# A feed-forward block of sixteen units: the first computed with eight plain products, and ScalarE's, VectorE's, GpSimd's and SyncE's queues reordered around it

## What was changed

Unit 0 computes its hidden tiles with plain products (`first_unit` on TensorE, ScalarE and VectorE): 96 matmuls where the seven products have 84. Its combinations on VectorE are gone, and the operand sums of the pair are made during it, for unit 1. The buffers of several weight and operand parts move. SyncE stores x1 of the last batch ahead of the weight loads for unit 2. In every later unit `hadamard2` for the next unit stands ahead of the output products, GpSimd makes the low part of one hidden tile, between its weight parts, and the statistics and the normalisation of a tile stand earlier in VectorE's queue. The first step of the attention's V weight is also moved ahead of the first K tile. The diff is cut to its core.

```diff
         NP = 7
         AW, XW = HT * GH * 4, HT * S * 4
-        r_aw = [[r_w[QW] + 2 * AW * n for n in range(4)] + [r_q + 2 * AW * n for n in range(3)],
-                [r_w[OW] + 2 * AW * n for n in range(4)] + [r_xt, r_xt + 2 * AW, r_val]]
-        r_bx = [r_w[VW], r_w[VW] + 2 * XW, r_h, r_h + 2 * XW, r_s, r_w[KW], r_w[KW] + 2 * XW]
+        r_aw = [[r_w[VW] + 2 * AW * n for n in range(4)] + [r_q + 2 * AW * n for n in range(3)],
+                [r_w[OW] + 2 * AW * n for n in range(4)] + [r_val, r_xt, r_xt + 2 * AW]]
+        r_bx = [r_w[QW], r_w[QW] + 2 * XW, r_h, r_h + 2 * XW, r_s, r_w[KW], r_w[KW] + 2 * XW]
...
             load_gb(0)
             for u in range(UNITS):
                 q = prep_in(u)
-                if q is not None:
-                    load_f2(q)
-                    if q + 1 < UNITS - 1:
-                        load_f(q + 1, 0)
-                        load_f(q + 1, 1)
                 if u == 0:
+                    load_f2(1)
                     for t in range(TT):
                         store_x1(NB - 1, t)
+                if q is not None and q + 1 < UNITS - 1:
+                    load_f(q + 1, 0)
+                    load_f(q + 1, 1)
+                    load_f2(q + 1)
                 if u < TT:
...
             pe.wait_ge(had2_ready, 1)
-            hadamard2(0)
             for t in range(TT):
                 project_tile("o", NB - 1, t)
+                if t == 1:
+                    for i in range(2):
+                        wait_tr(("f2", 0, i))
+                    hadamard2(0)
+
+            def first_unit():
+                for j in range(2):
+                    for i in range(GB):
+                        n = 2 * j + i
+                        hs = slice(i * P, (i + 1) * P)
+                        for which in range(2):
+                            if n == 0:
+                                pe.wait_ge(ot_ready, NB * TT - 1 + which)
+                            elif which == 0:
+                                pe.wait_ge(gated, n)
+                            else:
+                                pe.wait_ge(multiplied, n)
+                            for kt in range(KT):
+                                half, k = kt // HT, kt % HT
+                                b_n = ((0, 1), (B12, 5))[j][half]
+                                if n == 0 and k == 0:
+                                    pe.wait_ge(a_lo, a_count(0, 2 * which + half))
+                                if i == 0 and which == 0 and k == 0:
+                                    pe.wait_ge(b_lo_dve, count(B_DVE, 0, b_n))
+                                a, x = 2 * which + half, b_slot(b_n)
+                                mm = three(bank[which][:, :], aw_hi[0][a][:, k, hs], aw_lo[0][a][:, k, hs],
+                                           bx_hi[x][:, k, :], bx_lo[x][:, k, :], kt == 0, kt == KT - 1)
+                            mm.then_inc(product_done, 1)
+                        if j == 0:
+                            transposes([("h2", 1, kt) for kt in range(2 * i, 2 * i + 2)], xh2_1)
+                    if j == 1:
+                        pe.wait_ge(st_mod, 2 * KT)
+                        hadamard2(1)
+                    outputs(0, j)
 
             def product(slot, n, i):
...
                 outputs(u, 1)
                 if transposed:
                     tile_transposes(u)
                 outputs(u, 0, last)
-                if more:
-                    hadamard2(q + 1)
...
                 elif n == 6:
                     act.wait_ge(f_tr, 2 * q + 2)
                 else:
-                    act.wait_ge(s_step, 4 * q + {3: 1, 4: 2, 2: 3, 5: 4}[n])
-                if q == 0 and n == 4:
-                    act.wait_ge(att_full, KT * NB)
-                if q == 1 and n == 4:
+                    act.wait_ge(s_step, 4 * (q - 1) + {3: 1, 4: 2, 2: 3, 5: 4}[n])
+                if q == 1 and n == 5:
                     for t in range(TT):
                         act.wait_ge(st_x1[t], 16 * NB)
...
             stage_modulate(0, range(2, KT))
-            operand_hi(0, 1)
-            weight_hi(0, 1)
-            stage_modulate(1, range(2))
-            weight2_raw_hi(0)
-            stage_modulate(1, range(2, KT))
+            operand_hi(0, 0)
+            weight_hi(0, 2)
             inverse_out(NB - 1, 0)
             for g in range(KT):
                 if g + 1 < KT:
                     inverse_out(NB - 1, g + 1)
                 to_hi(("a", NB - 1, g))
-            operand_hi(0, 3)
-            weight_hi(0, 2)
-            weight2_to_hi(0)
-            weight_hi(0, 3)
-            operand_hi(0, 2)
-            operand_hi(0, 4)
-            weight_hi(0, 4)
-            operand_hi(0, 5)
-            weight_hi(0, 5)
-            operand_hi(0, 6)
-            weight_hi(0, 6)
+                if g == 0:
+                    operand_hi(0, 1)
+                if g == 1:
+                    weight_hi(0, 3)
+                if g == 2:
+                    weight2_raw_hi(0)
+            weight2_to_hi(0, 0)
 
             def hidden_hi(u, j, i):
...
 
-                if u and prep_of(u) != prep_of(u - 1):
-                    weight2_to_hi(prep_of(u))
+                if prep_of(u) != prep_of(u - 1):
+                    weight2_to_hi(prep_of(u), u)
                 for i in range(GB):
-                    if u >= 1:
+                    if u == 1:
+                        act.wait_ge(hid_lo, 3 + i)
+                    else:
                         act.wait_ge(multiplied, after(HIDDEN, u - 1, (0, i)))
                     copy(i)
-                prepare(0, 1)
+                    if i == 0 and q is not None:
+                        weight2_raw_hi(q)
+                prepare(0, 1, 3, 4)
                 operands(0, 1)
                 silu_0(0)
...
 
-            for u in range(UNITS):
+            def first_unit():
+                for j in range(2):
+                    for i in range(GB):
+                        n = 2 * j + i
+                        act.wait_ge(product_done, 2 * n + 1)
+                        if j:
+                            act.wait_ge(hid_lo, n - 1)
+                        nc.scalar.activation(s1[i][:, :], bank[0][:, :], ACT.Silu).then_inc(gated, 1)
+                        if j == 0:
+                            stage_modulate(1, range(2 * i, 2 * i + 2))
+                        act.wait_ge(multiplied, n + 1)
+                        nc.scalar.activation(hd_hi[j][:, i, :], s1[i][:, :], ACT.Copy).then_inc(hid_hi, 1)
+                        if j == 0 and i == 1:
+                            operand_hi(0, B12)
+                            operand_hi(0, 5)
+                            weight2_raw_hi(1)
+                            weight_hi(1, 0)
+                            weight_hi(1, 1)
+                        if j == 1 and i == 0:
+                            operand_hi(0, 3)
+                            weight_hi(1, 3)
+                            weight_hi(1, 4)
+                            weight_hi(1, 2)
+                operand_hi(0, 2)
+                operand_hi(0, 4)
+                operand_hi(0, 6)
+                weight_hi(1, 5)
+                weight_hi(1, 6)
...
                 if g < 3:
                     add_residual(dve, NB - 2, g + 1)
-                if g == 1:
+                if g == 2:
                     operand_lo(0, 1)
             weight2_raw_lo(0)
-            operand_sum(0, 3)
-            operand_sum(0, 4)
-            weight2_to_lo(0)
-            operand_sum(0, 2)
-            residual(NB - 1, 0)
-            operand_lo(0, 3)
-            residual(NB - 1, 1)
-            operand_lo(0, 2)
-            residual(NB - 1, 2)
-            operand_sum(0, 6)
-            residual(NB - 1, 3)
+            for t in range(TT):
+                residual(NB - 1, t)
+                if t >= 1:
+                    add_residual(dve, NB - 1, t - 1)
+                if t == 1:
+                    weight2_to_lo(0)
+            add_residual(dve, NB - 1, TT - 1)
+
+            def first_unit():
+
+                def hidden(j, i):
+                    n = 2 * j + i
+                    dve.wait_ge(gated, n + 1)
+                    dve.wait_ge(product_done, 2 * n + 2)
+                    nc.vector.tensor_tensor(s1[i][:, :], bank[1][:, :], s1[i][:, :], ALU.mult).then_inc(multiplied, 1)
+                    dve.wait_ge(hid_hi, n + 1)
+                    nc.vector.tensor_tensor(hd_lo[j][:, i, :], s1[i][:, :], hd_hi[j][:, i, :].bitcast(F32), ALU.subtract).then_inc(hid_lo, 1)
+
+                def evacuate(j):
+                    for t in range(TT):
+                        dve.wait_ge(out_full, 4 * j + t + 1)
+                        nc.vector.tensor_copy(acc[:, j * TT + t, :], out_ps[t][:, :]).then_inc(out_evac, 1)
+
+                hidden(0, 0)
+                hidden(0, 1)
+                operand_lo(0, B12)
+                operand_lo(0, 5)
+                evacuate(0)
+                for which in range(2):
```

(128 more changed lines are left out.)

194 lines of the change are left out of this document (108 added, 86 removed).

## What the kernel has to compute

```python
# x: (4, 512, 512); W1, W3: (2048, 512); W2: (512, 2048); all float32
h = layernorm(x) * (1 + ca) + sa
qp, kp = elu(q(h)) + 1, elu(k(h)) + 1              # 16 heads of 32
attn = (qp @ (kp.T @ v)) / (qp @ kp.sum() + eps)   # linear attention
x = x + ga * (attn @ o_w.T + o_b)
h = layernorm(x) * (1 + cb) + sb
hidden = silu(h @ W1.T) * (h @ W3.T)               # (4, 512, 2048)
hidden = fwht(hidden)                              # Walsh-Hadamard over 2048
x = x + gb * (hidden @ W2.T)
```

## The kernel as it stood

| what | value |
|---|---|
| time, median of 3 runs | 886.38 us (885.68 to 886.46) |
| profiled execution: time, span | 884.37 us, 882.6 us |
| TensorE matmuls busy | 786.3 us (89% of the span) |
| VectorE busy | 649.8 us (74%) |
| ScalarE busy | 367.5 us (42%) |
| GpSimd busy | 487.0 us (55%) |
| mean granted clock of TensorE | 0.969 of full speed |
| chain that ended last | PE 61%, DVE 22%, issue 6%, ACT 4%, POOL 3% |

### Profiler output for the unedited kernel

The page is one execution under the profiler, slowest core; times in us unless marked ns, Lnnn a source line. Parts: engine busy times, 40 slices in busy tenths (PEclk is TensorE's granted clock), DMA queues, the critical chain, the costliest instruction groups (busy, mean ns, idle before and its releaser), DMA issues.

```text
span 882.6 us, 10381 instructions
## 1 busy us (share of the span) xinstructions
PE 786.3 (89%) x3445; PEld 615.6 (70%) x3445; DVE 649.8 (74%) x920; ACT 367.5 (42%) x617; POOL 487.0 (55%) x358
## 2 busy tenths in 40 slices
PE   6898999999996946988989899978999999999997
PEld 3674776877864735766867678766787787787775
DVE  5787484666778645889788776799868768768758
ACT  3656554664646232343434433332433333433421
POOL 4436428547459971626446165685753653653693
PEclk9999999999998987999999999998999999999999
DMA  8854324315623322322323123202431221221032
GB/s 232 183 122 144 106 62 157 104 41 187 145 71 95 84 43 78 72 58 38 78 43 72 30 43 62 82 25 96 96 60 39 46 59 38 46 58 37 0 96 95
DMA packets 199191, 71.16 MB, mean 81 GB/s; under 512 B 174428, under 2 KB 176480, under 8 KB 199144
## 3 DMA queue, kind: packets, MB, share of 16 engines
q1 hardware_dynamic: 182632, 66.39, 29.9%
q10 hardware_dynamic: 16512, 4.19, 2.1%
HBM read 57.94 MB, written 12.60 MB: 80 GB/s over the span
## 4 chain that ended last, share of the span: by engine, by line
PE 61%; DVE 22%; issue 6%; ACT 4%; POOL 3%; SPq 2%; DMA 1%; ACTq 0%; DVEq 0%
PE bank L636 19%; PE bank L638 18%; PE bank L637 18%; DVE u L1708 5%; DVE u L1667 5%; DVE hd_lo L1712 2%; SPq L498 2%; DVE xb L1801 1%; PE bank L745 1%; ACT hd_hi L1243 1%; DVE stage L1498 1%; DVE val L1377 1%; DVE bx_lo L1472 1%; DVE inv L1391 1%; PE bank L766 1%
## 5 line engine op out<-in xcount | busy, mean ns | idle before, releaser
L636 PE MATMUL bank<-bx_hi,aw_hi 128*128 128x512 f32 x448 | 176.9, 395 | 7.7 <-DVE g L1667 5.0
L638 PE MATMUL bank<-bx_hi,aw_lo 128*128 128x512 f32 x448 | 176.2, 393 | 0.0
L637 PE MATMUL bank<-bx_lo,aw_hi 128*128 128x512 f32 x448 | 176.2, 393 | 0.0
L1869 POOL TENSOR_TENSOR aw_lo<-ftr,aw_hi 128x512 fp32r<-128x512 f32 x75 | 98.6, 1331 | 82.1 <-ACT aw_hi L1044 82.0
L636 PE MATMUL bank<-f_hi,hd_hi 128*128 128x512 f32 x256 | 106.4, 416 | 41.5 <-DVE hd_lo L1712 33.4
L636 PEld LDWEIGHTS bank<-bx_hi,aw_hi 128*128 128x128 f32 x448 | 84.9, 189 | 27.5 <-issue 8.5
L1667 DVE TENSOR_TENSOR u<-bank,u 128x512 f32<-128x512 f32 x128 | 84.7, 682 | 25.2 <-PE bank L638 25.2
L637 PE MATMUL bank<-f_lo,hd_hi 128*128 128x512 f32 x256 | 102.2, 399 | 0.0
L638 PE MATMUL bank<-f_hi,hd_lo 128*128 128x512 f32 x256 | 102.0, 399 | 0.0
L637 PEld LDWEIGHTS bank<-bx_lo,aw_hi 128*128 128x128 f32 x448 | 85.0, 190 | 18.5
L638 PEld LDWEIGHTS bank<-bx_hi,aw_lo 128*128 128x128 f32 x448 | 84.8, 189 | 18.7
(11 more groups left out here) (215 smaller groups left out, 1735.7 us busy)
## 6 DMA issues: line engine op xcount, KB each, us to landing
fraw<-in_L_ffn_W_dram SPq DMA_DIRECT2D x448, 32.0 KB, 1.8
f2raw<-w_hadamard_scratch SPq DMA_DIRECT2D x15, 512.0 KB, 3.6
wmx<-in_L_wmod_dram SPq DMA_DIRECT2D x4, 1024.0 KB, 6.6
c_raw<-in_L_ffn_W_dram SPq DMA_DIRECT2D x16, 256.0 KB
xt<-_attn_hidden_states_dram SPq DMA_DIRECT2D x16, 256.0 KB, 2.7
w_hadamard_scratch<-c_out ACTq DMA_DIRECT2D x8, 512.0 KB, 4.4
x_scratch<-xt SPq DMA_DIRECT2D x16, 256.0 KB, 2.0
xp<-x_scratch SPq DMA_DIRECT2D x16, 256.0 KB, 2.7
```

The source lines that it names most:

```text
L636: nc.tensor.matmul(o, l_hi, r_hi, start=first, stop=False)
L637: nc.tensor.matmul(o, l_hi, r_lo, start=False, stop=False)
L638: return nc.tensor.matmul(o, l_lo, r_hi, start=False, stop=last)
L1869: nc.gpsimd.tensor_tensor(aw_lo[q % 2][n][:, :, :], a_source(q, n), aw_hi[q % 2][n][:, :, :].bitcast(F32), ALU.subtract).then_inc(a_lo, 1)
```

## Timing with the edit

The kernel now needs 5.6% less time.

The changed kernel takes 836.5 us (median of four runs, 834.57 to 837.25) where the kernel before takes 886.03: a ratio of 0.9443, 95% interval 0.9419 to 0.9466, or 49.5 us less. The forecast was 853 us, range 841 to 867.

A forecast was written before the change was run, and what follows sets the result against it. TensorE sets the time, 786 of 882.6 us busy, so only its idle time can be won: 16 + 4 + 7 + 8 = 35 us, less 2 us for new waits, gives 886.4 - 33 = 853 us, range 841 to 867.

The forecast's parts named there:

- the end of the attention: Before the first unit: the 5.6 us wait for f2z_lo goes behind two output projections, less VectorE operand work: 4 us.
- The later units: All later units: four Hadamard matmuls fill the first hd_lo wait, GpSimd takes one of VectorE's four subtractions: 8 us.
- The tiles: First four units after unit 0: xb normalised before the c12 sums, against its 9.4 us wait: 7 us.
- The first unit: Unit 0: stores ahead of weight loads leave 3 of 19.5 us idle, 2 us back from clock: 16 us won.
- new waits: First two units: new waits on GpSimd, 2 us taken off the gain.
- The way to the slow side: 15 later units: GpSimd's late subtraction and reciprocal root cost 3 us each, 45 us lost, 898 us; chance of slower 0.04.

## Afterwards

### Why the forecast of 853 us was too high

The forecast named the right places and the right direction, and was 16.5 us above the measured 836.5 us, outside its range. It missed the main cause of the gain, the hold that GpSimd's work puts on VectorE's. Gains inside the kernel are read below at the mark of a unit, the moment at which VectorE starts its second group of evacuations into `acc`; units 1 to 4 also normalise tiles, and a plain unit is one of 9 to 14.

**The main cause.** At the end of each later unit VectorE multiplies pairs of tiles in SBUF (the gated products) and subtracts to get the low parts hd_lo, and TensorE waits for these. In the kernel before, GpSimd ran its 2.4 us split of the raw second weight just beside them, and these operations, with two inputs in SBUF, lasted until GpSimd's was over: the product took 2.71 us and not 0.68 in a plain unit, and in a unit with tiles an hd_lo took 2.36 and a product 1.77 us. The change moves that split to the front of GpSimd's queue. That move alone, made in the kernel before, gives 871.05 us, 14.9 us less, while VectorE's products and low parts take 15.5 us less; taken back alone in the changed kernel it costs 19.9 us (856.43 us), of which some 6 us are TensorE's waits for the split itself. So it is worth 15 to 20 of the 49.5 us, and no other single part was seen to be worth as much. The rest: 7.5 us for the order of stores and loads, measured in the kernel before, and 7.7 and 5.5 us for the tiles and the Hadamard products, measured in the changed one. The 3.6 us won at the end of the attention were not tried alone.

**The later units: the step that failed.** The forecast gave them 8 us, from four Hadamard matmuls (0.9 us) that fill TensorE's wait for the hidden tile and from one subtraction moved from VectorE to GpSimd, and did not ask why VectorE came late; the hold was put at nothing. Units 1 to 4 and the rest won 19.2 + 14.5 = 33.7 us, against 15 forecast with the tiles. With only the Hadamard products put back behind the output products, a plain unit takes 31.5 us, the same as with the change; the 5.5 us lost (842.0 us) are in the units with tiles, where TensorE then waits 1.7 to 2.1 us for the hidden tile in each of units 2 to 4. There this part of the forecast was right. With the subtraction back on VectorE the kernel takes 835.7 us: nothing. Once the split has moved, there is hardly a wait left in a plain unit for the Hadamard products to fill: the seven products end at 659.2 us, and hd_lo at 659.5. The list of waits names who came last (hd_lo), not what delayed it, and a forecast that stops at the name pays for the wrong item.

**The tiles: right.** The forecast took 7 us for normalising the tiles earlier in VectorE's queue, from a wait of 9.4 us. With the statistics and the normalisation alone at their old places the changed kernel takes 844.2 us, 7.7 us more. That units 1 to 4 won 19.2 us in all has for its other reasons the split and the Hadamard products: with only the split moved early, in the kernel before, a unit with tiles already falls from 37.4 to 34.5 us.

**The first unit: the mechanism right, the sum 5 us too large.** The forecast took 16 us for stores that no longer stand behind 32 weight loads in SyncE's queue, 4 us for the end of the attention, and 2 us off for new waits. At the mark of unit 0 the change is 13.4 us ahead, not 18. The 4 us were right: the first product of unit 0 starts at 293.78 us and not at 297.39, 3.6 us earlier. The unit itself, from there to its mark, won 9.8 us (52.6 to 42.8) where 14 were forecast. With the stores first and nothing else changed, the kernel before takes 878.45 us, and this stretch 43.7 us, 8.9 us less. So SyncE's order gives nearly all that the unit won at this mark, and the plain products, the moved operand sums and what else changed there about 0.9 us. The wait of 14.5 us is gone, but a new one of 6.7 us has come at the start of unit 1, where VectorE makes the low part of the second weight only after the operand sums and four evacuations, and the mean granted clock is 0.76 of full speed in that stretch, between TensorE's two levels. The same hold is at work there: three of these sums took 2.32, 2.31 and 3.35 us where the first took 1.18, 4.4 us more. That this is why the unit fell short is read from the trace and was not tried alone.

**The way to the slow side: did not occur.** The forecast named as its strongest risk that GpSimd's subtraction behind its weight parts, and VectorE's wait for the reciprocal root, would cost 3 us in each unit. In a unit with tiles GpSimd made the root in 0.71 us at 414.88, just ahead of the normalisation at 415.88, and TensorE had no wait for the subtraction. The root was close: with only the Hadamard products put back behind the output products, VectorE waits for it in three units with tiles, 5.0 us in all and 1.9 us at most.

Put back one at a time in the changed kernel, the split, the tiles, the Hadamard products and the subtraction cost 19.9 + 7.7 + 5.5 - 0.8 = 32.3 us, close to the 33.7 us by the marks. Such a sum need not come out, since the parts act on each other: the split alone is worth 14.9 us in the kernel before and 19.9 in the changed one. The order of the GpSimd weight parts and of the `u3` sums was not tried alone.

### What to carry to other kernels

When a wait list names VectorE, look at the durations inside its queue before pricing a remedy: an operation with two SBUF inputs that takes two to four times its shortest time beside a GpSimd operation is a matter of where GpSimd's queue puts its work, and the remedy is to order that queue so that its longest operation doesn't run beside VectorE's operations that TensorE waits for. GpSimd need not be done earlier for that: with only the split moved, its parts ended as late in a plain unit as before. But look at what moves into the freed place: there the first product fell from 2.71 to 0.91 us while the second rose from 0.68 to 1.78. A store that frees memory belongs ahead of a batch of loads in a queue that takes about half a microsecond for each issue (16.77 us for 32).

### What the runs showed of the hardware that was not expected

The hold is worth far more than its share of busy time: the gated product is one short operation of a unit of 33 us, and 2.0 us more in it (2.71 against 0.68) made TensorE wait 1.27 us. It acts both ways: in the kernel before with only the split early, two GpSimd weight parts beside these products took 3.54 us where two take 2.55. And in the trace its size follows the time at which the GpSimd operation ends: the held product ended 0.54 us behind it (698.13 and 697.59).

Taking one wait away also uncovered the hold elsewhere. With only the stores put ahead of the loads, GpSimd ran when before it had waited, and two products of the first unit went from 1.28 to 3.96 us; the 14.5 us wait was worth 9.1 us at the end of that unit and 7.5 us at the end of the kernel.
